# A four-layer cross-attention stack on eight cores: the second layer's weights normalised on GpSimd before the transposes, scores of layers two to four computed in row tiles, and a new order of calls

### What is the reference?

```python
# layer 1 of 4 ("layer 0" in the kernel): 16 heads of 64, 256 queries and keys
h = Wq @ z + Wi @ u;  q, k, v = split(h)
x = layernorm(Wo @ softmax((q + r_w_bias) k / 8) v + bo + z)
# layer 2 ("layer 1"): 16 heads of 16, 128 queries, keys = 128 context + 128 latents
q = latents @ q_w + q_b;  k, v = concat(ctx, latents) @ kv_w + kv_b
a = softmax(where(mask, q k / 16, -inf)) @ v @ out_w + out_b + latents
x = gelu(rmsnorm(a) @ mlp_w1 + mlp_b1) @ mlp_w2 + mlp_b2 + latents
# layer 3 ("layer 2"): 16 heads of 16, 128 queries, 128 context keys
h = softmax(mask(layernorm(x) @ q_w ... k / 4)) @ v @ cproj_w + cproj_b + x
x = h + gelu(layernorm(h) @ fc_w + fc_b) @ proj_w + proj_b
# layer 4 ("layer 3"): 32 query heads of 8 in groups of 4 on 8 key heads, 128 keys
out = layernorm(softmax(q k / sqrt(8) + mask) @ v @ Wo + bo + x) * gamma + beta
```

### What does the change do?

- Scores of layers 1, 2 and 3 read only the 32 or 64 rows that hold their heads, two row tiles per unit in two PSUM banks, from operands spread over 2 or 4 places in place of 8. In layer 3 the fp32r split of queries and keys goes, and one float32 matmul stands for two fp32r ones.
- Layer 1: `exps` also sums each head's row (`accum_out`), VectorE inverts 128x2 sums per half (`recips`), GpSimd multiplies the weights by them (`normalize1`), and only then are they transposed. The matmuls by ones go; the values of two units are done in one call, and one copy puts the output of both into SBUF.
- Layer 3: sums go to their own bank, and one `reciprocal` of 128 rows serves two units.
- The order of calls changes on every engine from the end of layer 0 on; among others the keys and values of layers 2 and 3 are projected during layer 1.

The diff, cut to its core ("..." marks what is left out):

```diff
...
+ROW_TILE = 32
+QUAD3 = ROW_TILE // DH3
...
-        q_m = carve("q_m", [B, FC, HT, TOK])
+        q_m = carve("q_m", [B, FC, 2, TOK])
...
         gelu_t = carve("gelu_t", [B, IC, TOK])
...
-        q_st = carve("q_st", [B, GR3, TOK], F32R)
+        k_m2 = carve("k_m2", [B, FC, 4, TOK])
+        q_st = carve("q_st", [B, GR3 // 2, TOK])
+        k_m3 = carve("k_m3", [B, QUAD3, TOK])
...
-        k_hi_m = carve("k_hi_m", [B, KV3 * TOK], F32R)
-        k_lo_m = carve("k_lo_m", [B, KV3 * TOK], F32R)
...
+        def norm_of(layer, u):
+
+            return (u, 1) if layer == 2 else (u // 2, 2)
...
-            def scores(layer, b, u, halves=(0, 1)):
+            def scores(layer, b, u):
+
                 n = number(layer, b, u)
-                for half in halves:
-                    if n > N0:
-
-                        pe.wait_ge(scaled_halves, 2 * (n - 1 - N0) + half + 1)
-                    (scores1, scores2, scores3)[layer - 1](b, u, half).then_inc(scores_halves, 1)
+                if n > N0:
+
+                    pe.wait_ge(scaled_halves, 2 * (n - N0))
+                for mm in (scores1, scores2, scores3)[layer - 1](b, u):
+                    mm.then_inc(scores_halves, 1)
...
+                    if layer == 1:
+                        pe.wait_ge(probs_halves, 2 * (n - N0) + 2)
+                    else:
+                        pe.wait_ge(exp_halves, 2 * (n - N0) + half + 1)
...
-                pe.wait_ge(o_copied, n)
-                (values1, values2, values3)[layer - 1](n, b, u).then_inc(o_ready, 1)
+                if layer == 1:
+
+                    pe.wait_ge(o_copied, n - 1)
+                    values1(n, b, u).then_inc(o_ready, 2)
+                    return
+                if layer == 2 or u % 2 == 0:
+                    pe.wait_ge(o_copied, n)
+                (values2, values3)[layer - 2](n, b, u).then_inc(o_ready, 1)
...
+            def quadrant(g):
+                return slice(g * ROW_TILE, (g + 1) * ROW_TILE)
+
+            def scores1(b, u):
                 t, part = divmod(u, 2)
                 pe.wait_ge(q_m_ready[b][t], 1)
                 copied(f"k1_{b}")
-                for j in range(2):
-                    mm = pe.matmul(ps_s[:, 0, half, j * KEYS1:(j + 1) * KEYS1],
-                                   q_m[:, b, t, part * 4 + half * 2 + j, :], ks[:, b, t, :], start=True, stop=True)
-                return mm
+                last = [None, None]
+                for e in range(2):
+                    for half in range(2):
+                        own = quadrant(part * 2 + half)
+                        last[half] = pe.matmul(ps_s[:, 0, half, e * KEYS1:(e + 1) * KEYS1], q_m[own, b, t, e, :],
+                                               ks[own, b, t, :], start=True, stop=True)
+                return last
...
             def values1(n, b, u):
-                t, part = divmod(u, 2)
+
                 copied(f"v1_{b}")
                 for jt in range(2):
                     pe.wait_ge(pt_copied[jt], n + 1)
                     for e in range(2):
-                        for p in range(2):
-                            turned = pt[:, n % 2, jt, (p * 2 + e) * P:(p * 2 + e + 1) * P]
-
-                            row_o, row_sum = (part * 2 + p) * 32, ((1 - part) * 2 + p) * 32
-                            flags = dict(start=jt == 0 and e == 0, stop=jt == 1 and e == 1, skip_group_check=True)
-                            pe.matmul(ps_o[row_o:row_o + 32],
-                                      vpad[:, b, jt * 8 + t * 4 + part * 2 + p, e * 32:(e + 1) * 32], turned, **flags)
-                            mm = pe.matmul(ps_o[row_sum:row_sum + 32], ones_2[:, (1 - e) * DH:(3 - e) * DH], turned, **flags)
+                        for part in range(2):
+                            for p in range(2):
+                                quad = part * 2 + p
+                                mm = pe.matmul(ps_o[quad * 32:(quad + 1) * 32],
+                                               vpad[:, b, jt * 8 + u // 2 * 4 + quad, e * 32:(e + 1) * 32],
+                                               pt[:, (n - 1 + part) % 2, jt, (p * 2 + e) * P:(p * 2 + e + 1) * P],
+                                               start=jt == 0 and e == 0, stop=jt == 1 and e == 1, skip_group_check=True)
                 return mm
 
...
-            def scores2(b, t, half):
+            def scores2(b, t):
                 copied(f"q2_{b}")
                 pe.wait_ge(k_m2_ready[b], t + 1)
-                return pe.matmul(ps_s[:, 0, half, :], qs[:, b, t, :],
-                                 k_m2[:, b, t, half * 4:half * 4 + 4, :].rearrange("p h i -> p (h i)"),
-                                 start=True, stop=True)
+                return [pe.matmul(ps_s[:, 0, half, :], qs[HALF[half], b, t, :],
+                                  k_m2[HALF[half], b, t].rearrange("p h i -> p (h i)"), start=True, stop=True)
+                        for half in range(2)]
 
...
+            def scores3(b, g):
                 copied(f"q3_{b}")
                 pe.wait_ge(k3_m_ready[b], 1)
-                for k, part in enumerate((k_hi_m, k_lo_m)):
-                    mm = pe.matmul(ps_s[:, 0, half, :], q_st[:, b, g, :], part[:, b, half * 512:(half + 1) * 512],
-                                   start=k == 0, stop=k == 1)
-                return mm
+                pair, e = divmod(g, 2)
+                last = [None, None]
+                for half in range(2):
+                    own = quadrant(e * 2 + half)
+                    last[half] = pe.matmul(ps_s[:, 0, half, :], q_st[own, b, pair, :],
+                                           k_m3[own, b].rearrange("p h s -> p (h s)"), start=True, stop=True)
+                return last
 
...
+                        mm = pe.matmul(ps_sums[row_sum:row_sum + 32], ones_4[:, (3 - p) * DH3:(7 - p) * DH3], turned, **flags)
                 return mm
 
...
-            k1(0)
-            out0(1, 2, 1)
-            out0(6, 7, 1)
-            out0(7, PAIRS, 1)
+            keys2()
             scores(1, 0, 0)
+            values_in3()
             v1(0)
             scores(1, 0, 1)
             q1(1)
+            scores(1, 0, 2)
             k1(1)
+            scores(1, 0, 3)
             turn(1, 0, 0, (1,))
+            x1(1)
             turn(1, 0, 0, (0,))
-            scores(1, 0, 2)
-            values(1, 0, 0)
-            scores(1, 0, 3)
+            keys3()
+            scores(1, 1, 0)
+            turn(1, 0, 1, (1,))
             turn(1, 0, 1, (0,))
+            scores(1, 1, 1)
+            values(1, 0, 1)
             v1(1)
-            turn(1, 0, 1, (1,))
-            scores(1, 1, 0)
-            values(1, 0, 1)
             turn(1, 0, 2, (0,))
             turn(1, 0, 2, (1,))
-            scores(1, 1, 1, (0,))
-            keys2()
-            values(1, 0, 2)
+            scores(1, 1, 2)
+            turn(1, 0, 3, (0,))
             turn(1, 0, 3, (1,))
-            scores(1, 1, 1, (1,))
-            turn(1, 0, 3, (0,))
-            x1(1)
-            scores(1, 1, 2, (0,))
+            scores(1, 1, 3)
             values(1, 0, 3)
-            keys3()
             turn(1, 1, 0, (0,))
             turn(1, 1, 0, (1,))
-            scores(1, 1, 2, (1,))
             out_product(1, 0)
-            values(1, 1, 0)
+            turn(1, 1, 1, (0,))
             turn(1, 1, 1, (1,))
-            turn(1, 1, 1, (0,))
-            scores(1, 1, 3)
+            values_in2()
+            values(1, 1, 1)
             turn_norm(1, 0)
-            values(1, 1, 1)
...
                                             negate=True).then_inc(max_halves, 1)
 
             def invert_sums(layer, b, u):
-                own, src, _ = rows_of(layer, u)
+                _, units = norm_of(layer, u)
                 dve.wait_ge(o_ready, number(layer, b, u) + 1)
-                nc.vector.reciprocal(sums_inv[own], src).then_inc(sums_inverted, 1)
+                nc.vector.reciprocal(sums_inv[:], ps_sums).then_inc(sums_inverted, units)
 
             def copy_o(layer, b, u):
 
-                own, _, t = rows_of(layer, u)
-                dve.wait_ge(sums_inverted, number(layer, b, u) + 1 - N0)
-                nc.vector.tensor_tensor(att[own, b, t * TOK:(t + 1) * TOK], ps_o[own], sums_inv[own],
-                                        ALU.mult).then_inc(o_copied, 1)
+                t, units = norm_of(layer, u)
+                at = slice(t * TOK, (t + 1) * TOK)
+                if layer == 1:
+                    dve.wait_ge(o_ready, number(layer, b, u) + 1)
+                    nc.vector.tensor_copy(att[:, b, at], ps_o).then_inc(o_copied, 2)
+                    return
+                dve.wait_ge(sums_inverted, number(layer, b, u) + 1 - number(2, 0, 0))
+                if layer == 2:
+                    nc.vector.tensor_tensor(att[:, b, at], ps_o, sums_inv[:], ALU.mult).then_inc(o_copied, 1)
+                else:
+                    for own, other in (HALF, HALF[::-1]):
```

(225 more changed lines are left out.)

211 lines of the change are left out of this document (81 added, 130 removed), and 12 rows, old and new, of the table USES.

### Where does the old version spend its time?

How to read it: one execution, slowest core, us unless ns; L and a number is a source line. 1 busy time by engine, 2 the same in 40 slices (tenths; PEclk the granted TensorE clock), 3 DMA queues, 4 the chain that set the end, 5 groups by cost and what they waited for, 6 DMA issues and landing times.

```text
span 248.7 us, 5361 instructions; the slowest of 8 cores (245.0 to 248.7 us)
## 1 busy us (share of the span) xinstructions
PE 227.7 (92%) x2124; PEld 189.4 (76%) x2124; DVE 161.7 (65%) x308; ACT 147.2 (59%) x412; POOL 84.3 (34%) x76
## 2 busy tenths in 40 slices
PE   7699999999999999999999999899978999888670
PEld 3588979899898888898878789777557898666450
DVE  2247675574655822459897974649974359999855
ACT  4338687769666464125656466236865149899830
POOL 6036469466393333136000301490030194000003
PEclk9799999999999999999999999999997999999997
DMA  6666495965200000039700000000000000000001
GB/s 144 210 145 213 134 273 105 262 215 165 113 3 0 4 0 0 3 126 270 282 0 3 1 3 3 0 0 3 1 3 0 0 3 0 3 1 3 0 3 42
DMA packets 4696, 17.02 MB, mean 68 GB/s; under 512 B 704, under 2 KB 2496, under 8 KB 4032
## 3 DMA queue, kind: packets, MB, share of 16 engines
q1 hardware_dynamic: 4672, 16.68, 23.2%
HBM read 16.42 MB, written 0.26 MB: 67 GB/s over the span
## 4 chain that ended last, share of the span: by engine, by line
PE 68%; DVE 20%; ACT 5%; DMA 3%; issue 2%; POOL 1%; SPq 0%; POOLq 0%; DVEq 0%; ACTq 0%
PE ps_w L425 8%; PE ps_t L490 6%; PE ps_w L437 5%; PE ps_t L479 5%; PE ps_s L457 5%; PE ps_s L613 5%; DVE probs L1132 4%; PE ps_s L666 4%; PE ps_t L574 4%; DVE negmax L1140 4%; DVE sums_inv L1147 3%; PE ps_w L512 3%; PE ps_w L589 3%; PE ps_w L675 3%; DMA z_raw<-ctx_dram 3%; PE ps_s L706 3%
## 5 line engine op out<-in xcount | busy, mean ns | idle before, releaser
L1598 ACT ACTIVATE probs<-probs,negmax 128x128 f32<-128x128 f32 (+1 forms) x128 | 44.1, 421 | 15.6 <-DVE negmax L1140 15.5
L1794 POOL TENSOR_TENSOR probs<-probs,rsum 128x1024 f32<-128x1024 f32 (+1 forms) x16 | 29.4, 1841 | 32.0 <-DVE rsum L997 29.4
L1802 POOL TENSOR_SCALAR var_eps<-mv 128x1 f32<-128x1 f32 (+1 forms) x10 | 2.3, 234 | 108.3 <-DVE mv L1091 73.1
L1543 ACT ACTIVATE probs<-ps_s,negmax 128x256 f32<-128x256 f32 x64 | 29.8, 482 | 13.3 <-DVE negmax L992 10.5
L1605 ACT COPY pt<-ps_t 128x512 f32<-128x512 f32 x40 | 22.1, 584 | 14.8 <-PE ps_t L574 14.7
L1140 DVE TENSOR_REDUCE negmax<-probs 128x4 f32<-128x512 f32 (+1 forms) x40 | 26.1, 674 | 0.3
L1147 DVE RECIPROCAL sums_inv<-ps_s 64x128 f32<-64x128 f32 (+1 forms) x20 | 19.1, 954 | 10.2 <-PE ps_s L720 3.7
L574 PE MATMUL ps_t<-ident,probs 128*128 128x128 f32 x160 | 22.6, 278 | 0.6 <-ACT probs L1598 0.6
L425 PE MATMUL ps_w<-z_hi,w_hi 128*128 128x256 f32 x64 | 20.0, 313 | 2.1 <-DVE z_lo L1023 2.1
L574 PEld LDWEIGHTS ps_t<-ident,probs 128*128 128x128 f32 x160 | 17.8, 141 | 5.2 <-issue 2.5
L1784 POOL TENSOR_TENSOR w_lo<-w_raw,w_hi 128x1024 fp32r<-128x1024 f32 x7 | 16.6, 2371 | 13.0 <-ACT w_hi L1522 13.0
(11 more groups left out here) (148 smaller groups left out, 537.3 us busy)
## 6 DMA issues: line engine op xcount, KB each, us to landing
w_raw<-w_dram SPq DMA_DIRECT2D x7, 768.0 KB, 7.4
m_w<-wm_dram SPq DMA_DIRECT2D x2, 2048.0 KB, 13.5
a_w<-wa_dram SPq DMA_DIRECT2D x2, 1024.0 KB, 5.4
row<-rows_dram SPq DMA_DIRECT2D x1, 1376.0 KB, 7.9
w_raw<-w_dram SPq DMA_DIRECT2D x3, 256.0 KB, 5.9
a_w<-wa_dram SPq DMA_DIRECT2D x1, 704.0 KB, 4.1
wo<-wo_t_dram SPq DMA_DIRECT2D x1, 512.0 KB, 3.3
z_raw<-x_dram SPq DMA_DIRECT2D x1, 256.0 KB, 2.8
```

What stands on the lines that cost most here:

```text
L1543: ins = nc.scalar.activation(probs[:, slot, j * LEN:(j + 1) * LEN], ps_s[:, n % 2, h, it * LEN:(it + 1) * LEN], ACT.Exp, bias=negmax[:, sl ...
L1598: ins = nc.scalar.activation(part, part, ACT.Exp, bias=negmax[:, n % 4, j:j + 1], scale=1.0)
L1794: nc.gpsimd.tensor_tensor(pv, pv, rsum[:, n % 4, first:4].unsqueeze(2).broadcast_to(list(pv.shape)), ALU.mult).then_inc(probs_ready, 1)
```

### What were the times without the change?

| what | PE | DVE | ACT | POOL |
| --- | --- | --- | --- | --- |
| busy over the span, us | 227.7 | 161.7 | 147.2 | 84.3 |
| 110 to 130 us (start of layer 1), busy of 20.00 | 19.97 | 18.60 | 11.56 | 5.86 |
| 130 to 140 us (layer 1), busy of 10.00 | 10.00 | 8.23 | 5.35 | 0.00 |
| 140 to 150 us (end of layer 1), busy of 10.00 | 9.40 | 7.78 | 7.11 | 2.25 |
| 170 to 180 us (layer 2), busy of 10.00 | 10.00 | 9.44 | 8.00 | 0.00 |
| 210 to 220 us (layer 3), busy of 10.00 | 8.37 | 9.49 | 9.01 | 0.73 |
| 220 to 230 us (layer 3), busy of 10.00 | 9.23 | 9.74 | 9.63 | 0.00 |

### What was predicted before the run?

The prediction took TensorE to bound layer 1, and VectorE and ScalarE to be nearly full in layer 3. Savings of 4, 3 and 2 us in layers 1, 2 and 3 gave 250.3 - 9 = 241.3 us, range 236.5 to 247 us.

### Faster or slower?

Change in run time: -2.8%.

The changed kernel takes 243.20 us, the median of 4 runs (242.75 to 243.89), against 250.31 us before in the same session: a ratio of 0.9719, with a 95% interval of 0.9692 to 0.9745. Its profiled execution took 243.53 us, with a span of 241.7 us on its slowest core. All times and ratios here leave out the slower runs, in which one half of the chip mostly showed a lower clock: three of 11 runs with row tiles alone, and one of ten in each of three others.

What follows compares the result with a forecast made beforehand.

Steps and rivals of the forecast that it cites:

- Step 1: Layer 1: TensorE bounds it; paired float32 row tiles halve scores, 7.9 us less, and values and ones lose 4.3 us.
- Step 2: Layer 1: ScalarE reads 32 row sums at 213 ns, 6.8 us more, filling about 35 us; 4 us saved.
- Step 3: Layer 2: scores lose 3.8 us and the value projection moves away, but VectorE is at 9.44 of 10.00 us; 3 us saved.
- Step 4: Layer 3: VectorE loses 6.6 us, but exponentials remain, 30.0 us for 96, and ScalarE loses four query copies; 2 us saved.
- the 6.6 us that VectorE was to be spared: Layer 3: VectorE loses four of eight reciprocals of 955 ns and eight low parts of queries, 6.6 us.
- The forecast's 4, 3 and 2 us: Savings counted in layers 1, 2 and 3, together 9 us.
- The way in which the time could have come out slower: Row tiles do not overlap, layer 3 pays 6 us more, GpSimd lengthens layer 1's chains; about 252 us, chance of slower 0.06.

### Why was the prediction right in its time, and wrong in two of its steps?

The forecast was 241.3 us, 236.5 to 247 us; it is 243.20 us, from 250.31 us, a ratio of 0.9719 (0.9692 to 0.9745).

**The main cause** is TensorE's smaller work in layer 1: scores in row tiles, and no matmuls by ones. With the scores over all 128 rows again the changed kernel took 245.63 us (0.988 of the time before), with the ones put back 245.27 us (0.985), and with both 248.42 us, 0.9998 of the time before in its session. Layer 1 then took 39.7, 39.5 and 43.1 us, against 36.4 us in the changed kernel and 42.8 us before. What the rest of the change gives and takes adds up to nothing, but part of it is needed: GpSimd's normalising is what lets the matmuls by ones and the reciprocals go, and the reciprocals had to go too. With ones and reciprocals both put back the changed kernel took 257.46 us. And row tiles alone, in the old order and with the reciprocals, made the kernel 1.0049 times as long (1.0013 to 1.0085), as the waits show it because a chain through VectorE was as long as TensorE's work (in that run both halves of a unit's scores also wait together, as in the changed kernel). Without the eight reciprocals of layer 1 alone the old kernel took 0.9991 of its time; with row tiles as well, layer 1 shortened by 2.1 us, more than the 0.1 and 0.6 us of the two alone. The Trainium skill, "TensorEngine Tiling (Array Packing)", section "PSUM Bottleneck", says that tiling speeds up TensorE but not the emptying of PSUM, which may become the bottleneck after a fourfold speedup; the run with row tiles alone agrees, already at a speedup of 1.6 (a unit of scores in 1.06 us in place of 1.73 us), with TensorE waiting 2.2 us for VectorE to read the scores.

**Step 1: TensorE bounds layer 1, and float32 row tiles run in pairs.** Right, but only half of the bound was seen. A unit's scores go from 1.73 us to 1.06 us in the chain, not to half (0.87 us). Before and after (start, us, what):

```profile
123.40 1.73 PE ps_s L613 x8
```

```profile
109.04 1.06 PE ps_s L628 x8
...
116.19 2.08 ACT probs L1602 x8
```

The scores of layer 1 lost 6.5 us (15.6 to 9.1 us) and not 7.9 us, the ones 4.3 us as forecast. That VectorE's chain ran level with TensorE in the old kernel stood nowhere in the prediction: it priced TensorE's savings against ScalarE alone, and would have expected a gain from row tiles by themselves.

**Step 2: ScalarE caps the gain of layer 1 at 4 us, as each row sum costs it 213 ns.** Wrong. The forecast had ScalarE fill about 35 us of a stage of about 39 us. The stage, from the first scores to the last values, was 42.8 us and lost 6.4 us, and ScalarE was busy 28.68 of 37.00 us there, not all the time. The forecast added the duration of a read to that of an exponential, but the two overlap. ScalarE's timeline in the changed kernel (start, us, what):

```profile
116.19 0.51 ACT L1602 ACTIVATE probs<-probs,negmax 128x256 f32<-128x256 f32 x1 [2.06 <-DVE negmax L1149]
116.60 0.19 ACT L1602 ACTIVATION_READ_ACCUMULATOR probs<-probs,negmax 128x1 f32 x1
116.70 0.49 ACT L1602 ACTIVATE probs<-probs,negmax 128x256 f32<-128x256 f32 x1
117.10 0.19 ACT L1602 ACTIVATION_READ_ACCUMULATOR probs<-probs,negmax 128x1 f32 x1
117.19 0.49 ACT L1602 ACTIVATE probs<-probs,negmax 128x256 f32<-128x256 f32 x1
```

A read starts before the exponential has ended, and the next exponential before the read has ended. Four heads take 2.08 us, where four in a row took 1.71 us before (ScalarE's timeline, at 128.95 us): 0.37 us per unit or 0.09 us for each sum, 3.0 us for eight units and not 6.8 us. That the 4 us came out nearly right for the start of layer 2, which is 4.3 us earlier (160.1 against 164.4 us), is luck: it is so because layer 1 also starts 1.9 us later, which the forecast had not seen: the key projection of layer 2, 1.73 us, stands ahead of its first scores, and three cores had run at a lower clock before it.

**Step 3: layer 2 gives 3 us, by shorter scores and a value projection that moves away.** Wrong: it gave nothing, 37.8 us against 37.3 us. At its start TensorE waits 0.75 and 1.49 us, and on every core its granted clock falls to 0.50 (1.2 GHz) for 3 to 7 us. On the slowest core the scores of the next unit then take 2.1 us in place of 1.1 us. TensorE's timeline on the slowest core (start, us, what, and in brackets the idle time before):

```profile
161.64 1.13 PE L720 MATMUL ps_s<-k_m,qs 64*128 64x512 f32 x4 [0.75 <-issue]
164.26 0.69 PE L613 MATMUL ps_s<-ident,stage_n 128*128 128x128 f32 x2 [1.49 <-DVE stage_n L1110]
164.88 2.08 PE L720 MATMUL ps_s<-k_m,qs 64*128 64x512 f32 x4
166.89 2.07 PE L598 MATMUL ps_s<-lat_t,a_w 128*128 128x128 f32 x8
```

In the kernel before, the value projection (`a_w<-h_t`) stood between the scores of the two units and left no gap:

```profile
166.14 1.88 PE L706 MATMUL ps_s<-k_m,qs 128*128 128x512 f32 x4
167.86 1.89 PE L696 MATMUL ps_w<-a_w,h_t 128*128 128x256 f32 x8
169.59 1.88 PE L706 MATMUL ps_s<-k_m,qs 128*128 128x512 f32 x4
```

So the new order opened the gaps, and not the smaller work. With layer 1's scores and ones put back in the new order, TensorE waited 0.75 and 1.49 us at the same place and the clock fell on all eight cores; with row tiles in the old order it was 1.00 from 160 to 170 us on every core. The forecast counted the moved projection as a gain of layer 2 and nothing for what it had covered.

With 2.1 us of filler matmuls in these gaps the clock stayed at 1.00 (2.4 GHz), layer 2 took 35.8 us, and the kernel 240.97 us, 0.967 of the time before (0.9611 to 0.9729). Even so layer 2 is 1.5 us shorter than before and not 3 us. The Trainium skill, "TensorE: Matmul & The Clock Gate", Part 1, says that the array is throttled by default and that activity releases it; the traces agree, with 0.50 at the gaps and 1.00 where they were filled.

**Step 4: layer 3 gives 2 us, since the exponentials stay on ScalarE.** Right, and 1.5 us in size: 33.9 us against 35.4 us, with ScalarE busy 10.00 of 10.00 us in two stretches and the 96 exponentials at 29.6 us (30.0 before). Most of the 6.6 us that VectorE was to be spared there gained nothing more. No run takes the pieces of layer 3 apart.

**Where the sum met the time.** The forecast's 4, 3 and 2 us make 9 us. In the median core layer 2 starts 4.3 us earlier, takes 0.5 us longer, and layer 3 is 1.5 us shorter, 5.3 us in all. The metric moved by 7.1 us. The other 1.8 us are which core was slowest: before, it was one at 248.7 us, 3.1 us over the median core, and afterwards one at 241.7 us, 1.3 us over it. The one before had a clock of 0.84 from 10 to 20 us and of 0.83 from 185 to 195 us; it started layer 1 at 107.3 us (the others at 105.2 to 105.9 us) and took 38.7 us for layer 2, where five cores took 37.1 us. In the later sessions the kernel before took 248.3 to 248.5 us; against that, 243.20 us would be a gain of 5.1 to 5.3 us, an estimate from runs of different sessions. So that the metric came so near the forecast is in part luck. The way in which the time could have come out slower, row tiles that do not overlap, did not come about.

### What carries over to other kernels?

An engine that is busy all the time is not yet the only bound: another chain may be just as long, and then relieving either gives little or nothing (1.0049 and 0.9991 here) until both are relieved. Look at what TensorE would wait for next before counting its savings. Work that is moved to another place may have covered a wait where it stood, and the gap that it leaves can lower TensorE's clock; see in the windows after the change whether the granted clock held, and fill the gap with other work, or with matmuls whose result is not used, if it did not. Durations of neighbouring instructions may overlap, so take the price of one more from the distance of their starts. Where the metric is the slowest of eight cores, compare the median core and the stages too.

### What did the runs show of the hardware?

- Two float32 row tiles of 32 rows with 256 columns each overlap: a unit of four took 1.06 us in place of 1.73 us. One of 64 rows and 512 columns pairs as well, 1.11 us for two in place of 1.72 us.
- ScalarE's reading of a row sum, 191 ns long, adds about 0.09 us to an exponential of 128x256.
- On the slowest core of the changed kernel the granted clock fell to 0.50 after TensorE had been busy 1.25 and 0.77 us in two stretches of 2.00 us, without an idle time over 1.49 us.
- Leaving work out can make the slowest core no faster: with row tiles and without the reciprocals, the old order had its median core 2.6 us faster, and one at 247.0 us whose clock was 0.86 and 0.80 in layer 1.
- Eight reciprocals of 0.95 us on the chain between values and their copy cost 12.2 us: 5.0 us in layer 1 on the two cores whose clock held, and more on the six whose clock fell with it (0.66 from 130 to 140 us on the slowest).
